# Reordered per-image steps, and edge products issued as 64x64 blocks on both row tiles, in a four-layer convolution kernel

### What is the reference?

```python
x = x + _L0_conv_ref(_gn(x), weight, bias, offsets)  # each channel shifted by its own offset, then a 64x64 product
x = x + _L1_conv_ref(_gn(x), K)                      # one 3x3 kernel for every channel
x = x + _L2_conv_ref(_gn(x), w1, b1, ...)            # below
x = x + _L3_conv_ref(_gn(x), weight, bias)           # rfft2, high-pass mask, circular 3x3 convolution, irfft2

# inside _L2_conv_ref
def _haar_edge(x):
    a, b, c, d = the four pixels of each 2x2 block
    return (3.0 * a - b - c - d) * 0.5
edge = jax.image.resize(_haar_edge(x), x.shape, method='bilinear')
h = _bn(_conv3x3(x, w1, b1), g1, be1, m1, v1)
h = jnp.where(h > 0, h, a_prelu[0] * h)
h = _bn(_conv3x3(h, w2, b2), g2, be2, m2, v2)
return x + h + edge
```

### What was edited?

Two things are changed. First, work is moved between the steps of each engine's list: the splits of layer 3 and of layer 0 are done in other chunks (layer 0 three a chunk instead of two), the first average of layer 3 is put in the middle of the first layer-1 chunk, the second average of each layer comes a chunk later, the statistics of layer 2 come ahead of a spectrum step, the masking comes first in VectorE's spectrum step, and the two folds behind the first convolution are done after its chunks 9 and 10. Second, a group of edge products was 12 matmuls of 128x128. Now step e has 8 rounds in each of which the upper row tile (even rows) takes one term of group e and the lower row tile one term of group e-1, each for two column tiles of 64. The groups start one chunk earlier on TensorE.

```diff
@@ -69,7 +69,7 @@
 GN0_AT = 7
 GATHERS = 6
 GN1_AT = 9
-EDGE_AT = 6
+EDGE_AT = 5
 SETUP_V = 21
...
@@ -99,12 +99,12 @@
 
 def split3_with(k):
 
-    return range(3 * (k - 1), 3 * k) if 1 <= k <= K1 // 3 else ()
+    return range(3 * k, 3 * k + 3) if 0 <= k < K1 // 3 else ()
 
 
 def split0_with(k):
 
-    return range(2 * k, 2 * k + 2) if 0 <= k < K0 // 2 else ()
+    return range(3 * k, min(3 * k + 3, K0)) if 0 <= k <= K0 // 3 else ()
 
 
...
@@ -275,7 +275,7 @@
 
         def edges_with(k):
 
-            return (k - EDGE_AT,) if k >= EDGE_AT else ()
+            return (k - EDGE_AT - 1,) if k >= EDGE_AT + 1 else ()
...
@@ -431,16 +431,15 @@
                 n, b = i + 1, i - 1
                 if back:
                     store_rows(b)
-                in_c1 = FFT_L1 + FFT_GAP
-                t0_after = {GN0_AT + 2 - FFT_AT + u: u for u in range(K1 - GN0_AT - 2)}
-                t0_after |= {in_c1 + u - (K1 - GN0_AT - 2): u for u in range(K1 - GN0_AT - 2, UNITS)}
-                gathers_from = max(t0_after) + 1
+                t0_after = [[u for u in range(UNITS) if GN0_AT + 2 - FFT_AT + (2 * u + 1) // 3 == s] for s in range(STEPS)]
+                gathers_from = FFT_L1 + FFT_GAP
                 done = 0
                 for s in range(STEPS):
                     if back:
                         spectrum_step(b, s)
-                    if front and s in t0_after:
-                        store_t0(n, t0_after[s])
+                    if front:
+                        for u in t0_after[s]:
+                            store_t0(n, u)
                     if front and s >= gathers_from:
                         if s == gathers_from:
                             front_done(n)
...
@@ -527,6 +526,7 @@
                 nc.tensor.matmul(PSS[:, col:col + 1], AV[:, :], src, start=True, stop=True).then_inc(gp[q], 1)
 
             def layer1(i, k, back):
+                b = i - 1
                 s0, n = chunk(k)
                 if k == 0:
                     eng.wait_ge(fl[1], due(i, 1, 1))
@@ -536,8 +536,12 @@
                 eng.wait_ge(lo[1], due(i, TC[1], min(k + 1, K0)))
                 if k >= CB:
                     eng.wait_ge(l1_ev, due(i, K1, k - CB + 1))
-                products(bank(PS[k % CB], n * W), conv_terms(PKw, lambda which, dx, part: win(A, s0 - 1 + which, n, part, dx - 1)))\
-                    .then_inc(l1_mm, 1)
+                terms = conv_terms(PKw, lambda which, dx, part: win(A, s0 - 1 + which, n, part, dx - 1))
+                for t, (lhs, rhs) in enumerate(terms):
+                    if back and k == 0 and t == len(terms) // 2:
+                        average(3, b, 0)
+                    mm = nc.tensor.matmul(bank(PS[k % CB], n * W), lhs, rhs, start=t == 0, stop=t == len(terms) - 1)
+                mm.then_inc(l1_mm, 1)
 
...
@@ -553,28 +557,40 @@
                     .then_inc(c1_mm, 1)
 
             def edges(i, b, e, back):
-                p = PF[e % 4]
+
                 if e >= 4:
                     eng.wait_ge(ed_act, due(i, 5 * EDGES, 5 * (e - 4) + 5))
                 elif back:
                     per = FFTS * (2 if e == 1 else 1)
                     eng.wait_ge(f_lo[e], due(b, per, per))
+                if e < UNITS:
+                    eng.wait_ge(lo[2], due(i, TC[2], min(2 * e + 3, K1)))
                 if e >= UNITS - 1:
-                    eng.wait_ge(lo[2], due(i, TC[2], K1))
                     eng.wait_ge(t2_zero, due(i, 2, 2))
-                if e < UNITS:
-                    s0 = U * e + 1
-                    n = min(U, HALF - s0)
-                    terms = [(ED[:, 2 * which + col, :], win(A, s0 - 1 + which, n, part, col, 2, HALF))
-                             for which in range(3) for col in range(2) for part in range(2)]
-                    products(bank(p, n * HALF, HALF), terms).then_inc(ed_mm, 1)
-                    return
-
-                for end, (first, second) in enumerate(((0, 1), (HALF - 1, HALF))):
-                    terms = [(EE[:, 4 * end + 2 * at_ + col, :], win(A, s, 1, part, col, 2, HALF))
-                             for at_, s in enumerate((first, second)) for col in range(2) for part in range(2)]
-                    mm = products(bass.AP(p, end * HALF, [[512, 128], [1, HALF]]), terms)
-                mm.then_inc(ed_mm, 1)
+                if e >= 1:
+                    eng.wait_ge(ed_half, due(i, 2 * UNITS, 2 * e))
+                eng.sem_inc(tiled, 1)
+
+                groups = [(e, 0)] * (e < UNITS) + [(e - 1, 1)] * (e >= 1)
+                terms = [(place, col, part) for place in range(2) for col in range(2) for part in range(2)]
+                for t, (place, col, part) in enumerate(terms):
+                    for to in range(2):
+                        for g, pi in groups:
+                            s0, which = U * g + 1, place + pi
+                            n = min(U, HALF - s0)
+                            rhs = at(A, ASIZE, [[ROW, n], [2, HALF]], FRONT + (s0 + which) * ROW + part * PITCH + col, pi * C, C)
+                            mm = nc.tensor.matmul(bass.AP(PF[g % 4], to * C * 512, [[512, C], [HALF, n], [1, HALF]]),
+                                                  ED[pi * C:(pi + 1) * C, 2 * which + col, to * C:(to + 1) * C], rhs,
+                                                  start=pi == 0 and t == 0, stop=pi == 1 and t == len(terms) - 1)
+                            if t == len(terms) - 1:
+                                mm.then_inc(ed_mm if pi == 1 else ed_half, 1)
+                if e == UNITS:
+                    p = PF[e % 4]
+                    for end, (first, second) in enumerate(((0, 1), (HALF - 1, HALF))):
+                        ends = [(EE[:, 4 * end + 2 * at_ + col, :], win(A, s, 1, part, col, 2, HALF))
+                                for at_, s in enumerate((first, second)) for col in range(2) for part in range(2)]
+                        mm = products(bass.AP(p, end * HALF, [[512, 128], [1, HALF]]), ends)
+                    mm.then_inc(ed_mm, 2)
 
...
@@ -699,12 +715,14 @@
                 n, b = i + 1, i - 1
                 for k in range(K1):
                     layer1(i, k, back)
-                    if back and k < 2:
-                        average(3, b, k)
-                    if front and GN0_AT <= k < GN0_AT + 2:
-                        if back and k == GN0_AT:
+                    if back and k == 2:
+                        average(3, b, 1)
+                    if front and k == GN0_AT:
+                        if back:
                             eng.wait_ge(gv[3], due(b, 6, 6))
-                        average(0, n, k - GN0_AT)
+                        average(0, n, 0)
+                    if front and k == GN0_AT + 2:
+                        average(0, n, 1)
                     if back and k >= FFT_AT:
                         spectrum_step(b, k - FFT_AT)
                 if back:
@@ -724,17 +742,19 @@
                     conv1(i, k)
                     if back and k < FFT_C1:
                         spectrum_step(b, FFT_L1 + FFT_GAP + k)
-                    for e in edges_with(k):
-                        edges(i, b, e, back)
+                    if EDGE_AT <= k <= EDGE_AT + UNITS:
+                        edges(i, b, k - EDGE_AT, back)
                 for q in range(PAIRS if back else K1 + 1):
                     pair(i, b, q, True, back)
                     if front:
                         for c in layer0_with(q):
+                            if c == 0:
+                                eng.wait_ge(ed_act, due(i, 5 * EDGES, 5 * EDGES))
                             layer0(n, c)
                         if q == GN1_AT:
                             eng.wait_ge(gv[2], due(i, 6, 6))
                             average(1, n, 0)
-                        if q == GN1_AT + 1:
+                        if q == GN1_AT + 2:
                             average(1, n, 1)
...
@@ -920,33 +940,30 @@
                 for k in range(3, 7):
                     split2(i, buf, k)
                 for k in range(K0):
+                    if k >= 1:
+                        conv1_hi(i, k - 1)
+                    conv1(i, k)
+                    if back and k < FFT_C1:
+                        spectrum_step(b, FFT_L1 + FFT_GAP + k)
                     if k + 7 < K1:
                         split2(i, buf, k + 7)
-                    conv1(i, k)
-                    if k >= 1:
-                        conv1_hi(i, k - 1)
-                    if back and k < FFT_C1:
-                        spectrum_step(b, FFT_L1 + FFT_GAP + k)
-                    if front:
-                        for c in split0_with(k + K1 - GN0_AT - 2):
-                            split0(n, c, not back)
+                    if front and k == FFT_C1 + 1:
+                        fold(0, n, P0w[:, 0, :], M0[:, :])
+                    if back and k == FFT_C1 + 2:
+                        fold(3, b, P3w[:, 0, :], M3[:, :])
                     for e in edges_with(k):
```

(60 more changed lines are left out.)

### What does the profiler show before the change?

How to read it: one execution, slowest core, us unless ns; L and a number is a source line. 1 busy time by engine, 2 the same in 40 slices (tenths; PEclk the granted TensorE clock), 3 DMA queues, 4 the chain that set the end, 5 groups by cost and what they waited for, 6 DMA issues and landing times.

```text
span 9077.7 us, 232953 instructions
## 1 busy us (share of the span) xinstructions
PE 8237.5 (91%) x88960; PEld 4881.4 (54%) x88960; DVE 5162.5 (57%) x9877; ACT 4074.2 (45%) x8130; POOL 2138.8 (24%) x2282
## 2 busy tenths in 40 slices
PE   3999999999999999999999999999999999999996
PEld 1555555555555555555555555555555555555555
DVE  3555565555665555665555655556655566655552
ACT  1444553444544445544445434445444455444442
POOL 1122221222212222212222212222122222122221
PEclk9999999999999999999999999999999999999998
DMA  4454555555545555555545455555555555555434
GB/s 97 91 109 103 112 110 117 114 104 106 119 107 119 107 106 111 110 117 116 107 100 118 107 118 112 104 107 114 112 119 107 106 112 111 116 116 109 102 63 93
DMA packets 2001382, 982.67 MB, mean 108 GB/s; under 512 B 1966037, under 2 KB 1966790, under 8 KB 2000198
## 3 DMA queue, kind: packets, MB, share of 16 engines
q1 hardware_dynamic: 1729350, 847.22, 44.8%
q10 hardware_dynamic: 270848, 119.57, 6.3%
HBM read 544.12 MB, written 528.73 MB: 118 GB/s over the span
## 4 chain that ended last, share of the span: by engine, by line
PE 64%; DVE 13%; issue 7%; ACT 7%; DMA 6%; SPq 2%; ACTq 0%; POOL 0%; DVEq 0%; POOLq 0%
PE PS L498 36%; PE PS L627 15%; PE PS L622 12%; DMA rows<-stage 4%; ACT z L762 2%; DVE ST L989 2%; DVE z L1122 1%; DVE Hb L1088 1%; ACT leak L762 1%; DVE z L1117 1%; DVE stage L1033 1%; DVE zm L1110 1%; DVE relu L1083 1%; ACT Hb L762 1%; SPq L303 1%
## 5 line engine op out<-in xcount | busy, mean ns | idle before, releaser
L627 PE MATMUL PS<-Hb,P2w 64*64 64x448 f16 x25920 | 1958.4, 349 | 108.7 <-DVE P3w L1062 107.2
L622 PE MATMUL PS<-Y,P3w 64*64 64x448 f16 x25920 | 1901.2, 351 | 32.1 <-DMA Y<-rowsy 19.4
L498 PE MATMUL PS<-A,PKw 128*128 128x448 f16 x8640 | 1686.7, 353 | 72.7 <-issue 65.4
L498 PE MATMUL PS<-A,P1w 128*128 128x448 f16 x8064 | 1619.7, 353 | 14.5 <-DVE P1w L1062 14.2
L627 PEld LDWEIGHTS PS<-Hb,P2w 64*64 64x64 f16 x25920 | 1147.8, 107 | 658.5 <-issue 190.9
L762 ACT ACTIVATE last_tmp<-PS,PR 128x448 f32<-128x448 f32 (+1 forms) x480 | 294.7, 614 | 2439.6 <-PE PS L622 2439.6
L622 PEld LDWEIGHTS PS<-Y,P3w 64*64 64x64 f16 x25920 | 1132.1, 107 | 445.8 <-issue 139.9
L498 PEld LDWEIGHTS PS<-A,PKw 128*128 128x128 f16 x8640 | 819.1, 99 | 857.4 <-issue 143.0
L1097 DVE SCALAR_TENSOR_TENSOR X<-PS,PC,X 128x448 f32<-128x448 f32 (+1 forms) x480 | 317.0, 661 | 1585.7 <-PE PS L627 1585.6
L498 PEld LDWEIGHTS PS<-A,P1w 128*128 128x128 f16 x8064 | 772.8, 96 | 789.3 <-issue 22.6
L989 DVE BATCH_NORM_STATS2 ST<-X 128x6 f32<-128x448 f32 (+1 forms) x1792 | 1051.2, 611 | 60.5 <-issue 47.0
(11 more groups left out here) (91 smaller groups left out, 9099.2 us busy)
## 6 DMA issues: line engine op xcount, KB each, us to landing
shifted<-stage SPq DMA_DIRECT2D x448, 232.0 KB, 4.0
moved<-shifted SPq DMA_DIRECT2D x2048, 50.8 KB, 2.2
A<-moved SPq DMA_DIRECT2D x448, 232.0 KB, 7.1
planes<-rows SPq DMA_DIRECT2D x512, 203.0 KB, 3.8
rowsy<-ystage SPq DMA_DIRECT2D x512, 199.5 KB, 3.3
X<-x SPq DMA_DIRECT2D x448, 224.0 KB, 4.1
Y<-rowsy ACTq DMA_DIRECT2D x352, 256.5 KB, 4.4
rows<-stage SPq DMA_DIRECT2D x384, 232.0 KB, 4.4
```

The source lines that it names most:

```text
L498: mm = nc.tensor.matmul(dst, lhs, rhs, start=opens and t == 0, stop=t == len(terms) - 1)
L622: mm = nc.tensor.matmul(acc, lhs, rhs, start=opens[0] and t == 0, stop=closes[0] and t == n1 - 1)
L627: mm = nc.tensor.matmul(acc, lhs, rhs, start=opens[1] and t == n1, stop=closes[1] and t == n1 + n2 - 1)
```

### How fast was the old version?

| | |
|---|---|
| median of three runs | 9083.85 us |
| profiled execution, its own time | 9079.63 us |
| span in the profile | 9077.7 us |
| TensorE (PE) busy | 8237.5 us, 91% |
| VectorE (DVE) busy | 5162.5 us, 57% |
| ScalarE (ACT) busy | 4074.2 us, 45% |
| GpSimd (POOL) busy | 2138.8 us, 24% |
| mean granted TensorE clock | 0.961 |
| chain that ended last | PE 64%, DVE 13%, issue 7%, ACT 7%, DMA 6% |

### What was predicted before the run?

TensorE, busy 91% of the span, was taken as the bound, losing short waits with half clock behind them. Terms 4 + 6 + 4 + 2 + 2 - 2 = 16 us an image, about 500 us in 31 images, gave 8580 us, range 8430 to 8780.

### Faster or slower?

The edit saved 7.1% of the run time.

The changed kernel takes 8434.78 us (median of four runs, 8428.38 to 8442.23) against 9079.46 us for the kernel before on the same chip: a ratio of 0.929, 95% interval 0.9272 to 0.9308, or 645 us less.

A forecast was written before the change was run, and what follows sets the result against it.

The forecast's parts named there:

- Edge blocks: Edge products: seven groups of 12 matmuls, about 18 us an image, become 8 steps of 8 rounds, 14 us; 4 us off.
- Folds: Fold of layer 3's weights, four chunks earlier: TensorE's once-an-image wait and about 3 us of half clock go; 6 us.
- Statistics of layer 0: Layer 0's average: the 3.10 us wait and slow chunk behind it go, as layer 3's splits start a chunk earlier; 4 us.
- Lone spectrum steps: Four lone steps of 20.5 us, bound by VectorE, which gets one pair of splits less and masks earlier; 2 us.
- First convolution: Lighter chunks in the first convolution give 2 us more an image.
- New waits in late layer 1: VectorE gets three splits a chunk beside the spectrum steps in late layer 1; new waits cost about 2 us an image.

### Why was the prediction right, and where its terms were off?

**The main cause.** The kernel became 645 us faster (ratio 0.929) because TensorE no longer waits for VectorE at fixed places in every image and no longer runs at half clock behind those waits. Its idle time fell by 350 us and what matmuls lost to the lowered clock by 180 us. With the edge products put back as whole 128x128 matmuls and the reordering kept, the ratio was still 0.9407: the reordering carries over four fifths of the gain and the 64x64 blocks 106 us.

**What the parts are worth.** Four kernels, each with one part undone, cost this much over the changed kernel: the edge blocks 106 us; the two folds of weights, back behind the first convolution, 137 us; VectorE's masking, back behind its first split of a spectrum step, and the old order of the lists in the first convolution, together 149 us; the first average of layer 3 with its splits, and the second average of layer 1, 171 us. The sum is 563 us. Each of these differences is uncertain by about 20 us. The other 80 us were not tried by themselves; among them are the splits of layer 0 and the earlier statistics of layer 2, which ended a wait of 1.5 us an image at layer 2's average, 46 us in all.

**Direction and bound.** The prediction said that short waits once an image, each with half clock behind it, were the loss, and forecast 8580 us with a range from 8430. That mechanism held, but the time fell at the very edge of the range, 5 us inside: the sum of 16 us an image was too small, for it was 20.2 us over 30 images. Terms missed in both directions, so part of the hit is luck.

**Edge blocks: 4 us predicted.** The term was too large for the stage. A step of eight rounds takes 1.79 us from start to start, where 14 / 8 = 1.75 us was assumed. But the group of twelve was taken by its busy time, 2.63 us, which holds the overlap with its neighbour; from start to start it is 2.47 us. Entering and leaving the 64x64 mode costs about 0.1 us each. With whole matmuls put back the stage took 2.1 us more an image and the kernel 3.4 us more, the rest in waits of layer 1 for a cause that stays open.

**Folds: 6 us predicted.** The right mechanism, a little over-sized. With the folds put back the pairs took 4.9 us more an image, 2.9 idle and 2.1 of matmuls at half clock, and the kernel lost 137 us, 4.4 us in each of 31 images. The estimate put the half clock at 3 us from one image. It was 1.3 to 3.0 us from image to image, 2.2 on the mean before the change, so that image was one of the dearer ones.

**Statistics of layer 0: 4 us predicted.** VectorE was late because the splits of layer 3 started late, as said: with them put back a chunk later, the wait at layer 0's average went from 1.0 to 2.7 us an image and layer 1 took 3.0 us more, 1.4 in the first eight chunks and 1.6 in the others, 1.2 of the latter half clock. Two readings were too large. The wait was taken as gone, but 1.0 us of its 2.9 is left. And the half clock behind it was read from one image, where the chunk took about 1.8 us too long; the mean is 1.1 us. Nor are these waits most of the 184.2 us on their line: they are 93 us, half of it, 40.3 is one wait at the start and 46 are at layer 2's average.

**Lone spectrum steps: 2 us predicted.** With the one behind layer 1's last chunk they gained 3.4 us, from 22.1 to 18.6 us, and 2.6 of it is half clock that no longer comes. With VectorE's masking alone put back 2.5 us came back. What the prediction left out is the wait of 1.5 us an image at layer 2's average, which stood among these steps with half clock behind it in every image; it is gone in every kernel with the new order of the statistics, but no run puts that order back alone. VectorE is busy for 15.39 of 16.60 us there, so it likely still bounds them. The wait for the first split of a spectrum step is 136.4 us in all after the change, against 48.0 before.

**First convolution: 2 us predicted for lighter chunks.** The size is near, 2.9 us less idle an image, but the reason was wrong for most of it. Only one chunk was relieved of splits. What removes most of these waits is either of two reorderings: with VectorE's masking put back they stayed away, with the order of the lists in the first convolution put back they stayed away (8411.02 us, ratio 0.9284), and with both put back the stage took 2.3 us more an image, with 2.28 us idle against 0.45. Before the change it was 3.32, so at most 1 us is left for the lighter chunk.

**New waits in late layer 1: 2 us of loss predicted.** This step failed. In one image VectorE's busy time rose from 22.55 of 36.30 us there to 25.41 of 35.90, 71%, and on the mean TensorE still had 0.52 us of idle time an image, less than the 0.89 before. The stage became 1.3 us shorter, mostly by the half clock behind layer 0's average. I had counted VectorE's work and not compared it with the stage's length.

**What was not priced at all.** The second average of layer 1 now comes two pairs behind the first. The old order made TensorE wait 1.9 us in each image, 61.8 us in all with the others of its kind, and put back it cost 2.9 us an image in the pairs. By stage, against 16 us predicted: layer 1 gained 2.9 us where 4 - 2 = 2 were predicted, the lone steps 3.4 for 2, the first convolution with the edges 6.0 for 4 + 2 = 6, and the pairs 7.8 for 6. These are the measured 20 us.

### What carries over to other kernels?

In a kernel whose TensorE is busy over 90%, list its waits by place in the loop first: here three of them, 2 to 3.5 us long, were worth more than a quarter fewer cycles in a product. Price a repeated wait from several iterations and not from the one at hand; here such waits cost 1.4 to 1.7 times their length. Two reorderings of the lists can cover for each other, so undo them together before calling one of them useless.

### What did the runs show of the hardware?

A wait of TensorE costs more than its length. Behind a 2.93 us wait the granted clock was 0.72 over the next 6 us, and a 1.91 us wait also stood in a stretch at 0.72. In these traces the clock is always at one of two levels, 1.0 or 0.5 (2.4 or 1.2 GHz). The Trainium skill (TensorE: Matmul & The Clock Gate, Part 1: The HAM clock gate) says that throttled is the default state and activity lifts it. The trace agrees: the clock was back at 1.00 in the next 6 us of matmuls. I had not expected half clock behind so short a wait, nor that it comes in some images only. Behind the 1.9 us wait in the pairs it came in 6 of 30 images before the change, and in 14 of 30, 0.8 us an image on the mean, with that wait put back.

Four 64x64 blocks at once with a stride of two elements keep the pace of whole matmuls (about 0.21 us a round of 448 columns), but each change into or out of this mode showed about 0.1 us.
